# Second-layer biases of a gated edge MLP: all written into PSUM ahead of the matmuls, by VectorE and ScalarE

**Profiler page.** How to read it: one execution, slowest core, us unless ns; L and a number is a source line. 1 busy time by engine, 2 the same in 40 slices (tenths; PEclk the granted TensorE clock), 3 DMA queues, 4 the chain that set the end, 5 groups by cost and what they waited for, 6 DMA issues and landing times.

```text
span 941.9 us, 99532 instructions
## 1 busy us (share of the span) xinstructions
PE 924.4 (98%) x41562; PEld 694.7 (74%) x41564; DVE 854.0 (91%) x1703; ACT 888.4 (94%) x1601; POOL 483.9 (51%) x1017
## 2 busy tenths in 40 slices
PE   7999999999999999999999999999999999999995
PEld 4777777777777777777777777777777777777775
DVE  8899999999999999999999999999999999999986
ACT  5999999999999999999999999999999999999985
POOL 7554545555454545555454545555554545455543
PEclk9999999999999999999999999999999999999998
DMA  4444444444444444444444444444444444444423
GB/s 134 119 118 123 118 118 116 119 122 120 118 116 121 120 121 116 118 118 123 121 116 118 117 124 118 118 116 119 122 120 118 116 120 122 120 116 118 118 59 140
DMA packets 81169, 111.41 MB, mean 118 GB/s; under 512 B 22529, under 2 KB 30977, under 8 KB 81154
## 3 DMA queue, kind: packets, MB, share of 16 engines
q1 hardware_dynamic: 80578, 111.03, 42.6%
q10 hardware_dynamic: 576, 0.16, 0.1%
HBM read 107.95 MB, written 3.21 MB: 118 GB/s over the span
## 4 chain that ended last, share of the span: by engine, by line
PE 95%; issue 2%; ACT 1%; DVE 1%; POOL 1%; POOLq 0%; DVEq 0%; ACTq 0%
PE p_second L646 39%; PE p_first L627 35%; PE p_first L658 19%; PE p_second L638 2%; POOL y L200 1%; ACT hidden L385 0%; DVE p_second L454 0%; PE p_first L605 0%; PE p_second L612 0%; ACT silu L389 0%; DVE onehot L442 0%; ACT gate L390 0%; DVE msg L449 0%; PE p_second L747 0%; POOLq L60 0%
## 5 line engine op out<-in xcount | busy, mean ns | idle before, releaser
L342 POOL TENSOR_TENSOR sums<-sums,staged 128x48 f32 x784 | 295.9, 377 | 416.1 <-ACT staged L402 318.3
L646 PE MATMUL p_second<-w2g,hidden 64*64 64x64 f32 x25088 | 452.8, 219 | 4.8 <-issue 3.4
L454 DVE COPY p_second<-bias_two 128x512 f32<-128x512 f32 x588 | 405.2, 690 | 46.1 <-ACT silu L389 46.0
L385 ACT ACTIVATE hidden<-p_first,b1g 128x1024 f32<-128x1024 f32 x392 | 434.3, 1108 | 2.1 <-PE p_first L627 2.1
L646 PEld LDWEIGHTS p_second<-w2g,hidden 64*64 64x64 f32 x25088 | 427.1, 135 | 9.9 <-issue 6.6
L627 PE MATMUL p_first<-x_in,w1g 64*64 64x512 f32 x3136 | 419.2, 591 | 0.0
L658 PEld LDWEIGHTS p_first<-onehot,msg 64*64 64x64 f32 x12544 | 252.3, 134 | 223.5 <-issue 213.2
L449 DVE SCALAR_TENSOR_TENSOR msg<-gate,silu 128x512 f32<-128x512 f32 x392 | 268.4, 685 | 16.3 <-ACT gate L390 3.0
L658 PE MATMUL p_first<-onehot,msg 64*64 64x48 f32 x12544 | 259.4, 216 | 3.0 <-ACT gate L390 1.2
L389 ACT ACTIVATE silu<-p_second 128x512 f32<-128x512 f32 x392 | 233.3, 595 | 6.4 <-PE p_second L646 6.4
L390 ACT ACTIVATE gate<-p_second 128x512 f32<-128x512 f32 x392 | 238.3, 608 | 0.0
(11 more groups left out here) (55 smaller groups left out, 85.6 us busy)
## 6 DMA issues: line engine op xcount, KB each, us to landing
x_in<-x_edges SPq DMA_DIRECT2D x392, 256.0 KB, 2.7
x_t<-x_nodes SPq DMA_DIRECT2D x98, 32.0 KB, 2.4
out<-y SPq DMA_DIRECT2D x14, 224.0 KB, 2.4
dst_t<-dst_tiles SPq DMA_DIRECT2D x98, 16.0 KB, 2.1
dst_first<-dst_firsts SPq DMA_DIRECT2D x2, 98.0 KB, 3.4
w1g<-w_first ACTq DMA_DIRECT2D x1, 64.0 KB, 3.3
bias_two<-b_second ACTq DMA_DIRECT2D x1, 64.0 KB, 3.6
w2g<-w_second ACTq DMA_DIRECT2D x1, 32.0 KB, 3.7
```

Of the source, the lines that this page charges most:

```text
L342: pool.tensor_tensor(sums[:, bass.ds(at[h], WINDOW)], sums[:, bass.ds(at[h], WINDOW)], staged[s % BODY][:, h, :], ALU.add).then_inc(sums_a ...
L385: act.activation(hidden[s % 2][:, :, :], p_first[s % 2][:, :, :], ACT.Silu, bias=b1g1[:, 0:1])\
L454: dve.tensor_copy(p_second[s % 2][:, o, :, :], bias_two[:, o, :].rearrange("p (k d) -> p k d", k=1) .broadcast_to([P, 2 * TILES, D])).then ...
L646: last = pe.matmul(p_second[s % 2][D * h:D * h + D, o, t, :], hidden[s % 2][rows, h, edges], w2g2[rows, :], start=False, stop=True, skip_g ...
```

**Old kernel.**

| | before |
|---|---|
| time, median of 3 runs | 943.79 us (942.43 to 944.37) |
| the profiled execution: its time, its span | 943.79 us, 941.9 us |
| TensorE matmul, busy | 924.4 us (98%) |
| ScalarE, busy | 888.4 us (94%) |
| VectorE, busy | 854.0 us (91%) |
| GpSimd, busy | 483.9 us (51%) |
| mean granted TensorE clock | 0.995 |
| VectorE presets (L454), 588 | 405.2 us |
| bias matmuls on TensorE (L638), 392 | 41.6 us |
| edge distances `rel` on VectorE (L507), 98 | 17.9 us |
| `segment` (L658), share of the chain that ended last | 19% |
| `second` (L646), share of that chain | 39% |
| `first` (L627), share of that chain | 35% |

**Computes.**

```python
def reference(x, dst, edge_attr_64, W1, b1, W2, b2, G1, g1, G2, g2):
    h = silu(silu(edge_attr_64 @ W1 + b1) @ W2 + b2)
    g = sigmoid(silu(edge_attr_64 @ G1 + g1) @ G2 + g2)
    messages = h * g                                   # 400000 x 64
    summed = segment_sum(messages, dst, 12500)
    return layernorm(x + (x + summed))                 # over the 64 features, no gain or bias
```

**Patch.** All halves of `p_second` are preset by copies. VectorE writes seven of the eight halves of a body, ScalarE the eighth (half 0 for the chunk after next, at the end of the fourth step, behind `hidden`), and the bias matmuls are gone, with the bf16 bias rows that GpSimd prepared for them ahead of the loop. The edge distances `rel` (destination less window start) move from VectorE to GpSimd, but for the first body, and are int32 as their operands now are; they wait a step before where they are read. The load of `dst_t` now waits for the `rel` of one body earlier, and comes ahead of the load of the node features. The diff, cut to its core:

```diff
-PRESETS = 3
-        base = sb("base", [P, CHUNKS])
+        base = sb("base", [P, CHUNKS], i32)
-        rel = sb("rel", [P, CHUNKS, 2 * TILES])
+        rel = sb("rel", [P, CHUNKS, 2 * TILES], i32)
...
         # sync, body j
+                sp.wait_ge(rel_ready, j - 1)
+                load_dst_t(j)
                 sp.wait_ge(x_added, j)
                 load_nodes(j)
-                sp.wait_ge(rel_ready, j)
-                load_dst_t(j)
...
         # gpsimd, add(b, s), behind the two window sums
+            def relative(j):
+                chunks = bass.ds(j * BODY, BODY)
+                pool.wait_ge(dst_t_in, j * 16 + 16)
+                pool.tensor_tensor(rel[:, chunks, :], dst_t[:, chunks, :],
+                                   base[:, chunks].rearrange("p (c o) -> p c o", o=1).broadcast_to([P, BODY, 2 * TILES]),
+                                   ALU.subtract).then_inc(rel_ready, 1)
+                if s == 1 and not (isinstance(b, int) and b == BLOCKS - 1):
+                    relative(b + 1)
...
         # scalar, step(j, s), behind first(s + 2, hidden_ready)
+                if s == 3 and exists(c + 2):
+                    act.wait_ge(silu_ready, c + 1)
+                    act.activation(p_second[s % 2][:, 0, :, :], bias_two[:, 0, :].rearrange("p (k d) -> p k d", k=1)
+                                   .broadcast_to([P, 2 * TILES, D]), ACT.Copy).then_inc(act_biased, 1)
...
         # vector, step(j, s)
                 if exists(c):
-                    presets = (s + 2) % BODY < PRESETS and exists(c + 2)
-                    if presets:
+                    presets = exists(c + 2)
+                    if presets and s != 3:
                         dve.wait_ge(silu_ready, c + 1)
                         preset(s, 0, biased)
                     gated(c, s)
                     if presets:
                         preset(s, 1, biased)
-                if s == 3 and exists(c + 1):
-                    dve.wait_ge(dst_t_in, j * 16 + 32)
-                    relative(j + 1)
...
         # tensor, second(s, second_done)
                 pe.sem_inc(second_begun, 1)
-                for o in range(2 if s % BODY >= PRESETS else 0):
-                    rows = slice(D * o, D * o + D)
-                    for m in range(2):
-                        pe.matmul(p_second[s % 2][D * m:D * m + D, o, :, :], bias_ones[rows, :],
-                                  bias_rows[rows, :].rearrange("p (o n) -> p o n", o=1).broadcast_to([D, 2 * TILES, D]),
-                                  start=True, stop=False, skip_group_check=True)
                 for t in range(2 * TILES):
...
         # tensor, the loop
                     sums_of(c, s)
-                    if (s + 2) % BODY < PRESETS:
-                        pe.wait_ge(biased, presets(j, s + 2))
+                    pe.wait_ge(biased, presets(j, s + 2))
+                    if s == 3:
+                        pe.wait_ge(act_biased, j + 1)
                     pe.wait_ge(gate_ready, c + 1)
                     second(s + 2, second_done)
```

More of the change, by code:

```diff
@@ L73, in build @@
         b1g1 = sb("b1g1", [P, 1])
-        bias_in = sb("bias_in", [P, D])
         bias_two = sb("bias_two", [P, 2, D])
[L76 to L79, removed]
         warm_rows = sb("warm_rows", [P, P], bf16)
@@ L125, in build @@
         iota_ready, consts = sem("iota_ready"), sem("consts")
-        warm_rows_ready, bias_ones_ready, bias_step = sem("warm_rows_ready"), sem("bias_ones_ready"), sem("bias_step")
+        warm_rows_ready = sem("warm_rows_ready")
         first_begun, second_begun, seg_begun = sem("first_begun"), sem("second_begun"), sem("seg_begun")
         sums_zero, sums_third_zero = sem("sums_zero"), sem("sums_third_zero")
-        rel_ready, rel_ended = sem("rel_ready"), sem("rel_ended")
+        first_rel_ready, rel_ready, rel_ended = sem("first_rel_ready"), sem("rel_ready"), sem("rel_ended")
         outside_step, outside_counted = sem("outside_step"), sem("outside_counted")
@@ L134, in build @@
         onehot_ready, msg_ready = sem("onehot_ready"), sem("msg_ready")
-        biased, bias_two_in, bias_in_ready, second_warm = (sem("biased"), sem("bias_two_in"), sem("bias_in_ready"),
-                                                           sem("second_warm"))
+        biased, act_biased = sem("biased"), sem("act_biased")
+        bias_two_in, second_warm = sem("bias_two_in"), sem("second_warm")
         w_biased = sem("sweep_biased")
@@ L234, in _ @@
                     load_x(j, s)
+                sp.wait_ge(first_rel_ready, 1)
+                wait(sp, rel_ready, j - 1)
+                load_dst_t(j)
                 sp.wait_ge(x_added, j)
                 load_nodes(j)
-                sp.wait_ge(rel_ready, j)
-                load_dst_t(j)
             with sp.Fori(3, CHUNKS // SLOTS - 1) as j:
@@ L249, in _ @@
                 load_x(CHUNKS // SLOTS - 1, s)
-            sp.wait_ge(rel_ready, CHUNKS // BODY - 1)
+            sp.wait_ge(rel_ready, CHUNKS // BODY - 2)
             load_dst_t(CHUNKS // BODY - 1)
@@ L276, in _ @@
             pool.memset(warm_rows[:, :], 1.0).then_inc(warm_rows_ready, 1)
[L278 to L282, removed]
             pool.memset(fours[:, :], 4.0).then_inc(fours_ready, 1)
@@ L287, in _ @@
             pool.memset(sums[:, ZEROS[0]:ZEROS[1]], 0.0).then_inc(sums_zero, 1)
[L288 to L307, removed]
             pool.wait_ge(starts_in, 16)
@@ L343, in add @@
                                        staged[s % BODY][:, h, :], ALU.add).then_inc(sums_added, 1)
+                if s == 1 and not (isinstance(b, int) and b == BLOCKS - 1):
+                    if isinstance(b, int) and b == 0:
+                        pool.wait_ge(base_ready, 2)
+                    relative(b + 1)
                 if isinstance(b, int) and b == 0:
@@ L408, in step @@
                     first(s + 2, hidden_ready)
+                if s == 3 and exists(c + 2):
+                    if isinstance(j, int) and j == 0:
+                        act.wait_ge(bias_two_in, 16)
+                    act.wait_ge(silu_ready, c + 1)
+                    act.activation(p_second[s % 2][:, 0, :, :], bias_two[:, 0, :].rearrange("p (k d) -> p k d", k=1)
+                                   .broadcast_to([P, 2 * TILES, D]), ACT.Copy).then_inc(act_biased, 1)
             pipeline(act, step)
@@ L474, in step @@
                     dve.wait_ge(base_ready, 1)
-                    relative(0)
+                    relative_first()
                     dve.wait_ge(iota_ready, 1)
                 if exists(c):
-                    presets = (s + 2) % BODY < PRESETS and exists(c + 2)
-                    if presets:
+                    presets = exists(c + 2)
+                    if presets and s != 3:
                         dve.wait_ge(silu_ready, c + 1)
@@ L484, in step @@
                         preset(s, 1, biased)
-                if s == 3 and exists(c + 1):
-                    dve.wait_ge(dst_t_in, j * 16 + 32)
-                    if isinstance(j, int) and j == 0:
-                        dve.wait_ge(base_ready, 2)
-                    relative(j + 1)
                 if exists(c + 1):
-                    if s == 3 or isinstance(j, int) and c == -1:
-                        dve.wait_ge(rel_ready, j + 1 + (s + 1) // BODY)
+                    if isinstance(j, int) and c == -1:
+                        dve.wait_ge(first_rel_ready, 1)
+                    if s == 3:
+                        dve.wait_ge(rel_ready, j + 1)
                     wait(dve, seg_done, c)
@@ L502, in step, with relative_first @@
                     most()
[L504 to L509, removed]
+            def relative_first():
+                dve.tensor_tensor(rel[:, 0:BODY, :], dst_t[:, 0:BODY, :],
+                                  base[:, 0:BODY].rearrange("p (c o) -> p c o", o=1).broadcast_to([P, BODY, 2 * TILES]),
+                                  ALU.subtract).then_inc(first_rel_ready, 1)
             def bases(part):
@@ L662, in presets @@
             def presets(j, s):
-                return j * (2 * PRESETS) + 2 * (s // BODY * PRESETS + s % BODY + 1)
+                j, s = j + s // BODY, s % BODY
+                first = isinstance(j, int) and j == 0
+                return j * (2 * BODY - 1) + 2 * (s + 1) + (1 if s == 0 and not first else 0)
             def begin():
@@ L687, in _ @@
             begin()
-            pe.wait_ge(bias_ones_ready, 5)
-            pe.wait_ge(bias_step, 8)
             with pe.Fori(0, CHUNKS // BODY - 1) as j:
@@ L710, in _ @@
                 if s < 2:
-                    if (s + 2) % BODY < PRESETS:
-                        pe.wait_ge(biased, presets(CHUNKS // BODY - 1, s + 2))
+                    pe.wait_ge(biased, presets(CHUNKS // BODY - 1, s + 2))
                     pe.wait_ge(gate_ready, c + 1)
```

**Outcome.** New time over old: 1.0316, so slower.

The changed kernel takes 973.81 us (median of 4 runs, 972.43 to 975.20) against 944.08 us (942.43 to 945.51): 29.7 us slower, a ratio of 1.0316 with a 95% interval of 1.0293 to 1.0338. The profiled execution has a span of 971.9 us and a mean granted clock of 0.994 (941.9 us and 0.995 before), so the clock explains next to nothing of it.

A forecast was written before the change was run, and what follows sets the result against it. TensorE and ScalarE were taken to bound the loop together, at 2.26 us a chunk. ScalarE's copy less the removed bias matmuls added 15 to 25 us, late presets perhaps a few, giving 963 us, between 950 and 978.

The forecast's parts named there:

- The copy pushes the silu back by 0.5 to 0.6 us: ScalarE, between hidden and next silu: the 128x512 copy delays silu and gate; after 0.15 us slack, next segment 0.35 to 0.45 us late.
- Both rings of waits are full at 2.26 us: Loop: TensorE's sequence and segment, staged, hidden, next segment through ScalarE each take 2.26 us, so no delay is caught up.
- The bias matmuls cost 0.20 us a body: TensorE, one chunk per body: removing them saves 0.20 us in each of 98 bodies, 20 us if nothing took their place.
- Two chunks in a row with both of their VectorE copies behind the late silu: VectorE in the loop: two consecutive chunks carry both presets behind the delayed silu, which may add a few us.
- 15 to 25 us in all for the copy less the matmuls: Whole loop: ScalarE's copy costs 0.15 to 0.25 us a body more than the removed matmuls, 15 to 25 us in all.
- The edge distances on GpSimd are worth nothing on the path: Moving the distances from VectorE to half-idle GpSimd takes 17.9 us off VectorE's busy time but gains nothing on the path.
- strongest rival: ScalarE's ring has more slack and absorbs the late silu; only the matmuls' 20 us count, 924 us; chance of faster 0.11.

**Why the prediction was right.**

The forecast was 963 us, between 950 and 978; the kernel takes 973.81 us. The direction and the main cause held; the size came out at 29.7 us for a forecast of 19, as two terms were mis-sized and one was missing.

In what follows, a distance is the time from the start of one chunk's segment matmuls (the sums of its messages) to the start of the next chunk's. A body of the loop works four chunks and has four distances, and there are 98 bodies. From one segment to the next ScalarE runs gate, staged (the segment's sums out of PSUM), hidden and silu; a segment waits for hidden and for VectorE's messages, which are made from silu and gate.

**The main cause** of the slowdown is ScalarE's copy of the bias, one of 128x512 in each body of four chunks. With the copy and TensorE's wait for it left out of the changed kernel, the time fell from 973.81 to 930.32 us, 43.5 us, and the body from 9.48 to 9.07 us. The work that it replaced, four bias matmuls a body, is worth 13.3 us, as measured by leaving them out of the kernel before (944.51 to 931.18 us).

**The copy pushes the silu back by 0.5 to 0.6 us, and 0.35 to 0.45 us of it reach the next segment, as there is some 0.15 us of slack.** Right in mechanism. The silu came 0.52 us behind the copy's start, and 0.32 us reached the segment (2.58 us for 2.26), so the slack was 0.20 us; a copy of half the width, 0.31 us, left 0.11 us, the same slack. The 0.32 us lie below the forecast's 0.35 to 0.45.

**Both rings of waits are full at 2.26 us (TensorE's own sequence of matmul groups, and segment, staged, hidden, next segment through ScalarE), so nothing catches up.** Right: the three distances behind the long one were 2.33, 2.29 and 2.28 us and none was under 2.26.

**The bias matmuls cost 0.20 us a body.** Half right: left out of the kernel before, they took the long distance from 2.46 to 2.26 us, but two other distances rose to 2.30 and 2.28, so they were worth 0.14 us a body. Taking 0.20 as their whole worth read one distance and assumed that the others would stay.

**Two chunks in a row with both of their VectorE copies behind the late silu may add a few us.** Mis-sized: with VectorE's seventh copy of a body left out of the changed kernel, it took 963.38 us, 10.4 us less, and the three distances behind the long one fell from 2.33, 2.29 and 2.28 to 2.28, 2.26 and 2.27. The messages follow the late silu, behind a preset of 0.69 us, and their ends stand 0.31 us before the segment's weight loads, the least distance seen in any of these traces; before, it was never under 0.42 us. The two terms hang together: without ScalarE's copy, the same seven VectorE copies left a body of 9.07 us.

**15 to 25 us in all for the copy less the matmuls, and a few more through VectorE.** The loop lost 22.1 us, measured from the segment of the eighth chunk to that of the last, but not by the forecast's parts. The long distance grew from 2.46 to 2.58 us, 0.12 us a body or about 12 us, which is less than the 15 to 25 forecast for it; the other three grew by 0.12 us together, about 12 us again, where a few were forecast. (By these distances, means over 100 to 900 us, the loop would have lost 24 us.) That the loop's total fits is luck in part: the one miss made up for the other.

**The edge distances on GpSimd are worth nothing on the path.** Right: moved alone, in the kernel before, they left 944.51 us for 945.12.

**The term that was missing** is the start: the forecast priced the loop alone. The diff also takes GpSimd's preparation of bias rows out of the start. GpSimd's clamp of the window starts and its memset then ran when VectorE came to the first window bases, and a VectorE instruction of 0.17 us took 6.12 us, until the memset was over. The eighth chunk's segment came 7.1 us late, for good. With one wait added, so that GpSimd begins only behind that instruction, it took 0.17 us and the kernel 966.18 us, 7.6 us less. With the loop's 22.1 us and the start's 7.1 us, 29.2 of the 30.0 us between the spans of the two profiled executions are told.

The forecast's strongest rival, that the late silu is absorbed and the kernel takes 924 us, did not come about: the slack was 0.20 us, and the copy needed 0.52. Its 924 us would not have come without the copy either: the kernel before took 931.18 us with its bias matmuls left out.

**What to carry to other kernels.**

An engine that looks a few per cent idle is not free: price an added instruction by its distance from start to start, less the slack at the next wait that it delays (here 0.52 less 0.20 us), and then follow the delay on to the engines that feed from it, as it can bind a second time there. What a removed instruction is worth is found by leaving it out alone; the distance it stood in tells only the most that it can give back. And a diff that clears an engine's work ahead of the loop moves everything behind it to other times: look at what it then meets.

**What the runs showed of the hardware.**

In the changed kernel a VectorE tensor_scalar on 128x4 int32 did not end while GpSimd worked, for two GpSimd instructions in a row: it started at 6.09 us, the first GpSimd instruction ended at 8.64 us, and it ended at 12.21 us, just behind the second, at 12.18. With GpSimd made to wait for it, it took 0.17 us. In the kernel before, the longer one for the rest of the bases, 128x388, met the same memset (12.24 to 15.82 us) and took 2.65 us, 13.39 to 16.04 us; with int32 for fp32 as its output, in the kernel before with only the edge distances moved, it met the memset too and took 2.66 us, and in the changed kernel, where it met no GpSimd work, 0.35 us. Not all of VectorE's work is held up: behind the start of that memset in the kernel before, the messages took 0.69 us and the one-hot matrix 0.55 us, for 0.69 and 0.57 us on average. The row in the timeline of the kernel before:

```profile
13.39 2.65 DVE L513 TENSOR_SCALAR base<-dst_first 128x388 f32<-128x388 int32 x1
```

The Trainium skill's page "SBUF — State Buffer", in the section "Who interferes with whom", says that GpSimd and a VectorE instruction in a two-port mode take one pair of SBUF ports as an exclusive lock for a whole instruction. The end 0.03 us behind GpSimd's memset agrees with that; no run here shows in which mode VectorE's instruction ran. VectorE's instruction did not get in between GpSimd's two, although it had started 2.5 us before the second: that one started at 8.60 us, the first ended at 8.64 us, so GpSimd left no gap.

The segment's weight loads came at the least 0.11 us behind the end of ScalarE's instruction (hidden) and 0.31 us behind the end of VectorE's (the messages), as the profile has them. A wait that looks 0.2 us loose behind a VectorE instruction may thus be the one that binds. Why the two differ was not tried.
